# Compare operands of the first edge loop placed in PSUM, and padding tiles of the edge list not gathered

## The diff under test

The partition numbers `place`, against which the first loop compares places, and the node numbers `lane` are copied into unused columns of the PSUM tile `psE`, one copy in each of its two banks, and both compares of the first loop read them there. The compare for `oh` becomes a tensor_tensor with a broadcast operand in place of a tensor_scalar with a per-partition scalar. The kernel receives the number of real edges: 3125 tiles hold any, 11 are padding alone. The first loop ends at group 782 (`NG`) of 784 and does not gather the padding tiles of its last group; the second loop runs all pairs of groups, but does not gather the 11 tiles.

```diff
--- before.py
+++ after.py
@@ -33,7 +33,7 @@
 
 
 def gnn(nc, x, dst, first, last, src_cols, dst_cols, next_cols, type_cols, w, W1, b1, W2, b2, U1, c1, U2, c2,
-        basis, comp_t, root, bias, out, n_real):
+        basis, comp_t, root, bias, out, n_edges):
     fp32, bf16, i32 = mybir.dt.float32, mybir.dt.bfloat16, mybir.dt.int32
     ALU, ACT, AX = mybir.AluOpType, mybir.ActivationFunctionType, mybir.AxisListType
 
@@ -44,6 +44,8 @@
     ITERS = ET // TPI
     NGRP = ITERS * GPI
     NPAIR = NGRP // 2
+    TILES = -(-n_edges // P)
+    NG = -(-TILES // (2 * GT)) * 2
     NB, _, _ = basis.shape
     NR = comp_t.shape[1]
     CH = 7
@@ -56,7 +58,7 @@
     EPS = 1e-5
     LOW = 3.0e38
     FAR = 2.0 ** 20
-    assert NT % (2 * CH) == 0 and 7 * MG * GE // 2 <= NP and NGRP % MP == 0 and D == P and ITERS >= 3 and NCH >= 8
+    assert NGRP - NG < GPI - 1 and NT % (2 * CH) == 0 and 7 * MG * GE // 2 <= NP and NGRP % MP == 0 and D == P and ITERS >= 3 and NCH >= 8
 
 
     p_tab = nc.dram_tensor("p_tab", (NP, D), fp32).ap()
@@ -104,6 +106,10 @@
         for u in range(2):
             step(NCH // 2 - 1, u)
 
+    def beyond(k, n):
+
+        return max(0, min(n, (k + 1) * n - TILES)) if isinstance(k, int) else 0
+
     def sweep(eng, step):
 
         for s in range(TURN):
@@ -111,7 +117,7 @@
         with eng.Fori(1, NGRP // TURN - 1) as i:
             for s in range(TURN):
                 step(i, s)
-        for s in range(TURN):
+        for s in range(TURN - (NGRP - NG)):
             step(NGRP // TURN - 1, s)
 
 
@@ -456,13 +462,14 @@
                 w2 = sb("w2", [P, D], fp32)
                 b1c = sb("b1c", [P, 1], fp32)
                 b2b = sb("b2b", [P, D], fp32)
-                place = sb("place", [P, 1], fp32)
                 if wide:
                     tail = sb("tail", [1, NGRP], i32)
                 psZ = ps("psZ", [P, 2, GE])
                 psM = ps("psM", [P, 2, GE])
                 psB = ps("psB", [P, 2, GE])
                 psE = ps("psE", [P, 2, GE])
+                laneP = [psE[:, c, W:2 * W] for c in range(2)]
+                placeP = [psE[:, c, 2 * W:2 * W + 1] for c in range(2)]
                 opening = not again and not wide
                 if opening:
                     w1b = sb("w1b", [P, D], fp32)
@@ -550,7 +557,7 @@
                             if there(k - GPI):
                                 pool.wait_ge(z_done, k - GPI + 1)
                                 pool.nop(nofuse=True)
-                            for j in range(GT):
+                            for j in range(GT - beyond(k, GT)):
                                 pool.indirect_dma_start(G[:, r, j, :], None, p_tab,
                                                         bass.IndirectOffsetOnAxis(ap=idxs[:, s, j:j + 1], axis=0)
                                                         ).then_inc(gathered[r], 16)
@@ -575,7 +582,7 @@
 
                             k, b, r = TURN * i + s, s % 2, s % GPI
                             n = TURN // GPI * i + s // GPI
-                            pe.wait_ge(gathered[r], 16 * GT * (n + 1))
+                            pe.wait_ge(gathered[r], 16 * GT * (n + 1) - 16 * beyond(k, GT))
                             for j in range(GT):
                                 nc.tensor.matmul(psZ[:, b, j * P:(j + 1) * P], G[:, r, j, :], ident[:, :], is_transpose=True,
                                                  start=j == 0, stop=False)
@@ -612,12 +619,12 @@
                             if there(k - 3):
                                 pick(k - 3, (s + 1) % 2)
                         sweep(pe, step)
-                        msg(NGRP - 1, 1)
-                        back(NGRP - 2, 0)
-                        pick(NGRP - 3, 1)
-                        back(NGRP - 1, 1)
-                        pick(NGRP - 2, 0)
-                        pick(NGRP - 1, 1)
+                        msg(NG - 1, 1)
+                        back(NG - 2, 0)
+                        pick(NG - 3, 1)
+                        back(NG - 1, 1)
+                        pick(NG - 2, 0)
+                        pick(NG - 1, 1)
 
                     @block.scalar
                     def _(act):
@@ -644,7 +651,9 @@
 
                     @block.vector
                     def _(dve):
-                        nc.vector.tensor_scalar(place[:, :], pidx[:, :], W - 0.5, None, ALU.min).then_inc(place_ready, 1)
+                        for c in range(2):
+                            nc.vector.tensor_scalar(placeP[c], pidx[:, :], W - 0.5, None, ALU.min).then_inc(place_ready, 1)
+                            nc.vector.tensor_copy(laneP[c], lane[:, :]).then_inc(place_ready, 1)
                         nc.vector.memset(R[:, 1, :], 0.0).then_inc(scanned, 1)
 
                         def onehot(i, s):
@@ -652,8 +661,8 @@
                             if there(k - GPI):
                                 dve.wait_ge(z_done, k - GPI + 1)
                             dve.wait_ge(places_loaded[r // 2], 16 * (TURN // GPI * i + s // GPI + 1))
-                            nc.vector.tensor_scalar(oh[0:WQ, r, :], pl[:, r // 2, b * GE:(b + 1) * GE], place[0:WQ, 0:1], None,
-                                                    ALU.is_equal).then_inc(onehot_ready, 1)
+                            nc.vector.tensor_tensor(oh[0:WQ, r, :], pl[:, r // 2, b * GE:(b + 1) * GE],
+                                                    placeP[b][0:WQ, :].to_broadcast([WQ, GE]), ALU.is_equal).then_inc(onehot_ready, 1)
 
                         def scan(i, s):
                             k, b, r = TURN * i + s, s % 2, s % GPI
@@ -673,7 +682,7 @@
                             nc.vector.tensor_tensor(O[:, b, :].rearrange("p (j d) -> p j d", j=GT),
                                                     psB[:, b, :].rearrange("p (j d) -> p j d", j=GT),
                                                     b2b[:, :].unsqueeze(1).to_broadcast([P, GT, D]), ALU.add)
-                            nc.vector.tensor_tensor(E[:, b, :, :], lane[:, :].unsqueeze(1).to_broadcast([P, GT, W]),
+                            nc.vector.tensor_tensor(E[:, b, :, :], laneP[b].unsqueeze(1).to_broadcast([P, GT, W]),
                                                     relL[:, bass.ds(k * GT, GT)].unsqueeze(2).to_broadcast([P, GT, W]),
                                                     ALU.is_equal).then_inc(picks_ready, 1)
 
@@ -700,7 +709,7 @@
                             dve.wait_ge(pass_step, 3)
                             nc.vector.tensor_scalar(npass[0:1, 0:1], npass[0:1, 0:1], 1.0, None, ALU.add).then_inc(pass_step, 1)
                             dve.wait_ge(pass_step, 4)
-                        dve.wait_ge(place_ready, 1)
+                        dve.wait_ge(place_ready, 4)
                         for s in range(HOT):
                             onehot(0, s)
                         dve.wait_ge(consts_loaded, 48)
@@ -710,7 +719,7 @@
 
                         def step(i, s):
                             k = TURN * i + s
-                            if not (isinstance(k, int) and k + HOT >= NGRP):
+                            if not (isinstance(k, int) and k + HOT >= NG):
                                 onehot(i + (s + HOT) // TURN, (s + HOT) % TURN)
                             if there(k - 1):
                                 scan(i - (s == 0), (s + TURN - 1) % TURN)
@@ -719,12 +728,12 @@
                             if there(k - 3):
                                 add(k - 3, (s + 1) % 2)
                         sweep(dve, step)
-                        scan(NGRP // TURN - 1, TURN - 1)
-                        picks(NGRP - 2, 0)
-                        add(NGRP - 3, 1)
-                        picks(NGRP - 1, 1)
-                        add(NGRP - 2, 0)
-                        add(NGRP - 1, 1)
+                        scan(NGRP // TURN - 1, TURN - 1 - (NGRP - NG))
+                        picks(NG - 2, 0)
+                        add(NG - 3, 1)
+                        picks(NG - 1, 1)
+                        add(NG - 2, 0)
+                        add(NG - 1, 1)
 
         win_moved = sem("win_moved")
 
@@ -1060,7 +1069,7 @@
                                 pool.wait_ge(pair_done, p - PPL + 1)
                                 pool.nop(nofuse=True)
                             for s in range(2 * q, 2 * q + 2):
-                                for j in range(GT):
+                                for j in range(GT - beyond(GPL * i + s, GT)):
                                     pool.indirect_dma_start(G[:, s, j, :], None, h2_tab,
                                                             bass.IndirectOffsetOnAxis(ap=idxs[:, s, j:j + 1], axis=0)
                                                             ).then_inc(l1_gathered[q], 16)
@@ -1099,7 +1108,7 @@
                             if there(p - BANKS):
                                 pe.wait_ge(sums_copied, p - BANKS + 1)
                             pe.wait_ge(sel_ready, p + 1)
```

(4 more changed lines are left out.)

## The computation

```python
def _L0_gnn_ref(h, w, src, dst, W1, b1, W2, b2, U1, c1, U2, c2):
    n = h.shape[0]
    msg_in = jnp.concatenate([h[src], h[dst], w[:, None]], axis=1)
    msg = jax.nn.relu(msg_in @ W1 + b1) @ W2 + b2
    agg = jax.ops.segment_max(msg, dst, num_segments=n)
    deg = jax.ops.segment_sum(jnp.ones((dst.shape[0],), jnp.int32), dst, num_segments=n)
    agg = jnp.where((deg > 0)[:, None], agg, jnp.zeros((), h.dtype))
    upd_in = jnp.concatenate([h, agg], axis=1)
    return jax.nn.relu(upd_in @ U1 + c1) @ U2 + c2

def _L1_gnn_ref(h, weight, w_comp, root_weight, bias, src, dst, rel_type):
    B, I, O = weight.shape
    R = w_comp.shape[0]
    W = (w_comp @ weight.reshape(B, I * O)).reshape(R, I, O)
    proj = jnp.einsum('ni,rio->nro', h, W)
    msg = proj[src, rel_type]
    agg = jax.ops.segment_sum(msg, dst, num_segments=h.shape[0])
    return jax.nn.relu(h @ root_weight + agg + bias)

h = jnp.maximum(_layernorm(x, axis=-1), 0.0)
x = x + _L0_gnn_ref(h, edge_weight, src, dst, ...)
h = jnp.maximum(_layernorm(x, axis=-1), 0.0)
x = x + _L1_gnn_ref(h, ..., src, dst, edge_type_8)
```

## Baseline

| | |
|---|---|
| time, median of 3 runs | 8190.63 us (8182.25 to 8192.45) |
| span of the profiled execution | 9683.0 us |
| GpSimd (POOL) busy | 6065.9 us, 63% |
| TensorE matmul (PE) busy | 6106.0 us, 63% |
| VectorE (DVE) busy | 3925.0 us, 41% |
| ScalarE (ACT) busy | 911.4 us, 9% |
| mean granted TensorE clock | 0.739 of full speed |
| first loop's gathers | from 87 us to 4951 us of the span |
| second loop's gathers | from 5084 us to 9617 us of the span |

### Profiler output for the unedited kernel

One profiled execution on the slowest core, in us unless ns is written; L12 is line 12 of the kernel. 1 busy time (PEld: TensorE's weight loads), 2 busy tenths in 40 slices (PEclk: granted clock), 3 DMA queues, 4 the chain that ended last, 5 costly groups with the idle time before them and its releaser, 6 DMA issues. The chain is left out here.

```text
span 9683.0 us, 98708 instructions
## 1 busy us (share of the span) xinstructions
PE 6106.0 (63%) x23786; PEld 4063.2 (42%) x23786; DVE 3925.0 (41%) x6979; ACT 911.4 (9%) x1485; POOL 6065.9 (63%) x6297
## 2 busy tenths in 40 slices
PE   5777777777777777777774455555455555544555
PEld 4444544445444444544453333333333333333333
DVE  4444444444444444444452333333333333333333
ACT  3111111111111111111131000000000000000001
POOL 4666666666666666666646666666666666666664
PEclk7777777777777778777886666666667666766677
DMA  5222222222332233323231111111111111111112
GB/s 153 80 80 81 79 81 80 80 81 79 81 80 80 79 81 81 81 79 81 79 98 43 47 46 46 47 46 47 47 45 47 46 46 47 46 47 47 46 47 61
DMA packets 517379, 646.42 MB, mean 67 GB/s; under 512 B 213282, under 2 KB 340458, under 8 KB 516948
## 3 DMA queue, kind: packets, MB, share of 16 engines
q0 software_dynamic: 200704, 411.44, 16.6%
q1 hardware_dynamic: 303844, 227.85, 8.5%
q10 hardware_dynamic: 12768, 6.42, 0.2%
HBM read 617.04 MB, written 28.13 MB: 67 GB/s over the span
## 5 line engine op out<-in xcount | busy, mean ns | idle before, releaser
L554 POOL DMA_INDIRECT G<-p_tab,idxs x3136 | 3069.7, 979 | 1796.7 <-issue 876.1
L1064 POOL DMA_INDIRECT hT<-h_tab,idxs x3136 | 2966.3, 946 | 1575.1 <-issue 925.8
L1105 PE MATMUL psA<-S,hT 128*128 128x256 f32 x3136 | 1013.3, 460 | 1059.5 <-issue 1050.9
L1105 PE MATMUL psA<-hT 128*128 128x256 f32 x3136 | 958.5, 436 | 1093.6 <-issue 1088.0
L665 DVE TENSOR_TENSOR_SCAN R<-mk,R,psM 128x512 f32<-128x512 bf16 x784 | 998.5, 1274 | 1329.0 <-remote 693.1
L601 PE MATMUL psE<-E,O 128*128 128x64 f32 x6272 | 1014.9, 316 | 555.9 <-DVE E L676 402.5
L589 PE MATMUL psM<-Z,w 128*128 128x512 f32 x1568 | 1050.3, 758 | 427.7 <-ACT Z L642 379.5
L1105 PEld LDWEIGHTS psA<-S,hT 128*128 128x128 f32 x3136 | 729.2, 234 | 1346.2 <-issue 1240.9
L1105 PEld LDWEIGHTS psA<-hT 128*128 128x128 f32 x3136 | 679.6, 218 | 1376.9 <-issue 1299.2
L601 PEld LDWEIGHTS psE<-E,O 128*128 128x128 f32 x6272 | 959.9, 234 | 632.4 <-DVE E L676 455.1
L585 PE MATMUL psZ<-oh,Qw 65*128 65x512 f32 x1568 | 974.3, 706 | 33.1 <-issue 21.7
(11 more groups left out here) (87 smaller groups left out, 3256.5 us busy)
## 6 DMA issues: line engine op xcount, KB each, us to landing
mk<-marks SPq DMA_DIRECT2D x392, 256.0 KB
G<-p_tab,idxs POOLq DMA_INDIRECT x3136
pl<-marks SPq DMA_DIRECT2D x392, 128.0 KB
hT<-h_tab,idxs POOLq DMA_INDIRECT x3136
Qw<-q_tab SPq DMA_DIRECT2D x784, 32.0 KB
xa<-in_x SPq DMA_DIRECT2D x28, 448.0 KB, 6.7
p_tab<-pr SPq DMA_DIRECT2D x14, 448.0 KB, 3.2
idxs<-in_src_cols SPq DMA_DIRECT2D x392, 8.0 KB
```

What stands on the lines that cost most here:

```text
L554: pool.indirect_dma_start(G[:, r, j, :], None, p_tab, bass.IndirectOffsetOnAxis(ap=idxs[:, s, j:j + 1], axis=0)).then_inc(gathered[r], 16)
L1064: pool.indirect_dma_start(G[:, s, j, :], None, h2_tab, bass.IndirectOffsetOnAxis(ap=idxs[:, s, j:j + 1], axis=0)).then_inc(l1_gathered[q], 16)
L1105: ins = nc.tensor.matmul(psA[:, b, u * NB * W:(u + 1) * NB * W], G[:, 2 * q + u, j, :], S[q // 2 % 2][:, q % 2, u * GT + j, :, :].rearrang ...
```

## Timing with the edit

Run time went down by 0.99%.

| | |
|---|---|
| time before, median of 4 runs | 8191.54 us (8182.25 to 8194.18) |
| time after, median of 4 runs | 8109.65 us (8108.05 to 8110.2) |
| ratio after to before, 95% interval | 0.9901 (0.9887 to 0.9915) |
| span of the profiled execution after | 8108.4 us |

The change saves 82 us (70 to 93 by the interval). The profile of after has a span that agrees with its timed runs; the profile shown of before has not (9683 us beside 8192 us), and this turns out to matter.

A forecast was written before the change was run, and what follows sets the result against it. The prediction took GpSimd's gathers to bound both edge loops. It put 88 us on shorter first-loop gathers and 27.5 us on padding tiles, counted on 105 us in all, and forecast 8085 us, range 8050 to 8135 us.

The forecast's parts named there:

- the 27.5 us: Padding tiles, both loops: leaving out 11 gathers of 1.25 us in each loop saves 27.5 us.
- GpSimd as the bound: Both edge loops: GpSimd's gathers, 3136 in each loop, follow one another every 1.25 us in long stretches and set the pace.
- That the SBUF compares lengthen gathers: First loop: gathers starting with compare E running, or about to, take 1.02 and 1.29 us against the usual 0.95 us.
- The size of that term: First loop's gathers: 33 ns excess x 3136 = 104 us; less 16 us for the opening, 88 us to go.
- A deduction that helped by luck: Whole saving: 105 us counted on in all, as gathers may be issued a little faster in the timed run.
- the prediction's examples: First loop: gathers of 1.02 and 1.29 us that started with E running, or about to.
- The opening: Start of the first loop: 16 us of the excess put down to other vector work, so not saved.
- The price on VectorE: First loop's one-hot: 488 ns to perhaps 670 ns, like add O with its PSUM operand; some 145 us, off GpSimd's path.

## Review

### Why the prediction was right in its direction and 24 us too large

**The main cause.** GpSimd's gathers follow each other without a break in both loops, so whatever lengthens or removes one moves the end. Moving the compares' operands to PSUM, done alone, took the kernel from 8178.1 to 8128.2 us: 50 us, all of it in the busy time of the first loop's gathers (3025 to 2973 us). Leaving out the padding tiles, done alone, took 33 us, with an interval of 21 to 47 that holds the 27.5 us of 22 gathers of 1.25 us. Together they make up the 82 us measured (8191.5 to 8109.7 us).

**GpSimd as the bound: right.** In the profile after, GpSimd's idle time in the loops is the issue time of 0.30 us between gathers and little else (949 of 973 us in the first loop, 940 of 961 us in the second).

**That the SBUF compares lengthen gathers: right.** With both compares in PSUM and all tiles gathered, no gather after the opening took over 0.96 us; with them in SBUF, in a second profile of the kernel before (span 8177 us), 343 of 2942 gathers between 300 and 4020 us were longer than the median by over 0.03 us, up to 1.21 us. It is the operand's memory and not the instruction's form: `oh` as a tensor_tensor with both inputs in SBUF, 678 ns long, made the kernel 8198.8 us, slower than before (8176.6 us); the same instruction with one input in PSUM, 672 ns long, gave the fast kernel. The Trainium skill, page "SBUF — State Buffer", section "SBUF: two separate sides", says that VectorE and GpSimd share a pair of SBUF ports, of which whichever operation starts first gets hold for the whole instruction, VectorE in a two-port mode or, against a GpSimd operation that reads SBUF, with two SBUF inputs. On VectorE's side the runs agree: the tensor_scalar and the tensor_tensor with SBUF inputs alone lengthened gathers, and the compares with a PSUM operand lengthened none: no gather over 0.96 us against up to 1.21 us. On GpSimd's side they differ: in that second profile 187 `E` that started 0.1 to 0.35 us into a gather took their usual 0.41 us, so a gather that started first does not hold the ports throughout.

**The size of that term: wrong, and this is the step that failed.** The prediction took 979 - 946 = 33 ns per gather as the excess, 104 us over 3136 gathers, and set 16 us aside for the opening, so that 88 us were to go. In an execution that ran at its timed speed the kernel before shows 965 ns and the kernel with the compares moved 948 ns: 17 ns, 52 us. The excess was read from a profiled execution of 9683 us, in which GpSimd waited some 1270 us in all for "remote" events that the timed runs do not have. The likely reason is that those waits shifted VectorE's operations against the gathers. No run shows this by itself, but the long gathers lie behind the waits: of the gathers two places after one that such a wait had held up, 135 of 256 took over 1.0 us, and of all gathers between 300 and 4920 us 504 of 2992. Durations of single instructions survived the held-up execution (the 512-element add `O` took 667 ns in it and 666 ns in the second profile of the same kernel); a mean that depends on which instructions coincide did not.

**A deduction that helped by luck.** The 88 us and the 27.5 us of the tiles are 115.5 us. The prediction counted on 105 us, because a gather "may be issued a little faster than under the profiler". No run shows that: in the profile of after, whose span agrees with its timed runs, the issue time is 0.30 us a gather, as it was in the long stretches of the profile that the prediction was read from. The deduction of some 10 us brought the forecast nearer to the measured 82 us for a reason that no run bears out.

**Which compare: the prediction's examples were of the lesser one.** They were gathers that started with `E` running, or about to, read from the held-up execution. Gathers lengthened by an `E` that starts just after them show there alone: of 64 gathers with `E` starting up to 0.03 us behind them, 40 took over 1.0 us (12 us in all, not in the counts that follow), and in the second profile of the same kernel, taken at timed speed, none of 11 did. Why is open. Of the compares that were running already when a gather started, `oh` lengthened it at timed speed about 360 times at a cost of 40 us, `E` 70 times at 9 us; in the held-up execution `E` did so 468 times at 65 us. The runs agree: with the padding tiles left out and only the operand of `oh` moved to PSUM the kernel took 8098.1 us, 0.9904 of before, as good as the whole change (0.9901); with the tiles left out and only that of `E` moved, 8132.7 us, 0.9948.

**The opening: right.** The mean that remains above the second loop's, 951 against 946 ns over 3125 gathers, is 16 us; 14 us of it lie in the 145 gathers before 300 us of the span.

**The price on VectorE: right in size, but not for the reason given.** `oh` went from 480 to 672 ns, 150 us more over the loop, where some 145 us were forecast from the other 512-element operation with a PSUM operand (666 ns). But `oh` as a tensor_tensor with both inputs in SBUF took 678 ns, and `E`, a tensor_tensor in both kernels, took 416 ns without and 415 ns with a PSUM operand. So it was the change of form from tensor_scalar to tensor_tensor that cost the time, and the PSUM operand cost nothing; that the number came out is luck in part. The longer `oh` did not reach the end: the loop stayed at GpSimd's pace, and no new wait of GpSimd appeared (21 us on TensorE, 20 us before). The Trainium skill, page "VectorE: DVE Perf Modes", section "Why PSUM operands drop a tier", says that a PSUM operand shuts out the mode that needs both SBUF read ports; no run here has a tensor_scalar with a PSUM operand, so the runs do not test it.

### What to carry to other kernels

Where GpSimd issues indirect DMAs back to back and sets the pace, look for VectorE operations with SBUF inputs alone among those that run beside them, and give each one operand in PSUM: a small constant is enough. For a tensor_tensor that was free here; turning a tensor_scalar into one cost 0.19 us each, which was no loss while VectorE had slack. Price a collision by counting, in a profile whose span agrees with the timed runs, how often the operation is running when a gather starts; a profile that is 18% longer than the runs may show other collisions. Here moving the operand of `oh` brought nearly everything, and the count at timed speed tells so: it shows which operand is worth a PSUM column.

### What the runs showed of the hardware that was not expected

- A compare with SBUF inputs alone that was running before a gather lengthens the gather when it is still running some 0.12 us after the gather's start. Of the gathers over 1.0 us with `oh` running at their start, all 235 in the second profile of the kernel before (span 8177 us) ended 0.80 to 0.83 us after `oh` ended, and all 304 in the run with the 678 ns tensor_tensor in SBUF 0.80 to 0.84 us after. An undisturbed gather takes 0.94 us, and 0.94 less 0.82 is the 0.12 us, an estimate. In that second profile 187 `E` and 104 `oh` started 0.1 to 0.35 us into a gather that no other compare met at its start; these gathers took 0.94 us. So the cost follows from phase, and a longer SBUF operation costs more than in proportion: with `E` in PSUM, `oh` in SBUF lengthened some 340 gathers both as a tensor_scalar of 0.48 us and as a tensor_tensor of 0.68 us, for about 37 us in all in the one case and 96 us in the other (their length above the median gather, between 300 and 3960 us of the span).
- The tensor_scalar meets the gather at a second moment. 27 `oh` that started 0.45 to 0.65 us into a gather, in the second profile of before, took 0.59 us on average instead of 0.47, and 18 that started 0.36 to 0.44 us in lengthened the gather to 0.99 us on average. The tensor_tensors with both inputs in SBUF show neither: 253 `E` in that profile that started 0.45 to 0.65 us in took their usual 0.41 us, and 110 `oh` in the run with the tensor_tensor in SBUF their 0.67 us. The time at stake is small, under 1 us of lengthened gathers.
- Between executions, the gathers of the second loop average 944 or 946 ns, whatever the kernel, also on one chip; 2 ns over both loops' 6250 gathers are about 12 us. With the padding tiles alone left out, the profiled execution, at 946 ns, took 8156.6 us, and the other three 8139.7 to 8144.1 us. A difference of a few ns between the first loop's gathers of two profiles is therefore read against the second loop's of the same profiles.
